# Last pair's query, key, value rows projected early and scaled late in a two-layer perceiver block

### Which function is being tuned?

```python
# L0 cross attention, on the layer-normed x; context is ctx_1024
h   = tanh(txt_proj[:, None, :, :] + feat_proj[:, :, None, :] + b)   # (8, 64, 256, 256)
rho = einsum('bftd,d->bft', h, w) + mask
att = softmax(rho)
txt_h = einsum('bft,btd->bfd', att, ctx)
x = x + tanh(txt_h @ Wcw.T + bcw) * features + tanh(txt_h @ Wcb.T + bcb)
# L0 self attention in blocks of 64 rows, on the layer-normed x
q, k, v = split(x @ W_qkv.T + b_qkv)
x = x + softmax(q k / 4) v @ W_out.T + b_out
# L0 feed-forward, two of eight experts for each row; then L1: memory attention over
summary = windows(ctx) @ ws_w.T          # 16-row windows, stride 8: 32 per batch
qk = summary @ qa_wk.T;  qv = summary @ qa_wv.T
memory = softmax(qa_q qk / 16) qv        # then RMS norms, L1 attention, L1 experts
```

### What does the change do?

The list `SUMS` is packed into the first three pairs, so that the last one holds no context sums. The keys and scores of the memory attention move from tiles 61 and 62 to tiles 50 and 54, with their copies. Queries and keys of the last pair are projected at tile 7 from the normed rows that are already transposed, kept unbiased in `qk0`, and multiplied later by the row factors, which one matmul of ones with a diagonal matrix spreads over all partitions. The value rows are projected before the factors are known, and scaled as they are copied. The softmax of the memory attention is divided at its output (`mscale`) and no longer at its probabilities. Four constants that VectorE built from two tensors at tile 8 are built by one-operand operations or memsets. The exponentials and the transposes of the third pair's scores move from tile 62 behind the loop, and half of the copy after them goes to ScalarE.

```diff
-        SUMS = (9, 12, 13, 15, 18, 20, 22, 30, 34, 36, 38, 45, 50, 52, 54, 56)
+        SUMS = (9, 12, 13, 14, 16, 18, 19, 21, 23, 24, 30, 34, 36, 38, 40, 45)
...
# ScalarE, behind the loop
-                    if n == NQ * PAIRS - 2:
-                        pair_exp(p - 1, slice(0, 4), 2)
+            pair_exp(NQ - 2, slice(0, 4), 2)
...
+            pair_probs_half(NQ - 2, TB[1][1])
             pair_gates(NQ - 1)
-            act.wait_ge(sem("pair_scale"), NQ)
-            act.activation(ln[:, NQ - 1, :], ln[:, NQ - 1, :], ACT.Copy, scale=srow[:, NQ - 1:NQ])\
-               .then_inc(sem("memT_ready"), 1)
...
-                act.activation(vheads[r, :, :, c, :], v_ps[r, :, :, c, :], ACT.Copy).then_inc(sem("vz_ready"), 1)
+                act.activation(vheads[r, :, :, c, :], v_ps[r, :, :, c, :], ACT.Copy, scale=srow[r, NQ - 1:NQ])\
+                   .then_inc(sem("vz_ready"), 1)
...
# TensorE, in the loop
-                    if n == NQ * PAIRS - 3:
+                    if n == SUMS[-1] + 5:
                         memory_keys()
-                    if n == NQ * PAIRS - 2:
-                        pe.wait_ge(sem("h_dve"), (p + 1) * PAIRS)
-                        pair_turn(p - 1, (0, 1))
+                    if n == SUMS[-1] + 9:
                         memory_scores()
...
+                if n == 7:
+                    pe.wait_ge(sem("gates_ready"), 1)
+                    pair_proj(NQ - 1, (0,))
...
# TensorE, behind the loop
-            pair_values(NQ - 2)
-            pair_back(NQ - 2)
-            warm(8, 5)
-            pair_rows(NQ - 1)
-            pair_out(NQ - 2)
-            pe.wait_ge(sem("mem_row"), 4)
+            pe.wait_ge(sem("h_dve"), NQ * PAIRS)
+            pair_turn(NQ - 2, (0, 1))
+            pe.wait_ge(sem("mem_exp"), 1)
...
-            pair_proj(NQ - 1, (0,))
+            pair_values(NQ - 2)
+            pair_proj(NQ - 1, (1,))
+
+            def scale_columns():
+
+                pe.wait_ge(sem("pair_scale"), NQ)
+                pe.matmul(bank[1][:, 0:P], C("ones"), sdiag[:], start=True, stop=True).then_inc(sem("pairT_tr"), 1)
+
+            scale_columns()
+            pair_back(NQ - 2)
             pe.wait_ge(sem("blk_ready1"), 1)
             pe.wait_ge(sem("blkA_ready"), 1)
             pair_scores(NQ - 1)
-            pair_proj(NQ - 1, (1,))
+            pair_out(NQ - 2)
...
# VectorE, constants (tile 8 before, tile 7 after; steps now by memsets ahead of the loop)
-                    link(dve.tensor_tensor(C("tri"), C("tri"), C("ones"), ALU.subtract))
-                    link(dve.scalar_tensor_tensor(out=steps[:], in0=C("iota")[:, 0:4], scalar=P + 0.35, in1=C("ones")[:, 0:4],
-                                                  op0=ALU.mult, op1=ALU.subtract))
-                    link(dve.scalar_tensor_tensor(out=steps[:], in0=C("ones")[:, 0:4], scalar=0.7, in1=steps[:],
-                                                  op0=ALU.mult, op1=ALU.add))
+                    link(dve.tensor_scalar(C("tri"), C("tri"), -1.0, None, ALU.add))
...
-                    dve.tensor_tensor(kblk[:, :, 0], bc(C("ones"), 1, KT), bc(V("bqkv")[:, 4:6], 2, P), ALU.mult)\
-                       .then_inc(sem("gates_ready"), 1)
+                    dve.tensor_scalar(bkm[:], V("bqkv")[:, 2:4], hm2[:, 1:2], None, ALU.mult)
+                    for k in range(KT):
+                        ins = dve.tensor_scalar(kblk[:, k, 0], C("ones"), V("bqkv")[:, 4 + k:5 + k], None, ALU.mult)
+                    ins.then_inc(sem("gates_ready"), 1)
...
# VectorE, behind the loop
+            dve.wait_ge(sem("pairT_tr"), NQ)
+            for i in range(2):
+                xs = slice(3 * i, 3 + i)
+                ins = dve.tensor_tensor(qk2[:, xs], qk0[i], bc(bank[1][:, 0:P], 1, 3 - 2 * i), ALU.mult)
+            ins.then_inc(sem("qk_evac"), 1)
```

More of the change, by code:

```diff
@@ L172, in perceiver @@
         qv = carve(2 * D).rearrange("p (h d) -> p h d", h=2)
+        at[0] = B * T
         mpr = carve(B * NWIN).rearrange("p (b n) -> p b n", b=B)
@@ L212, in perceiver @@
         eps = sb("eps", [P, 1])
+        bkm = sb("bkm", [P, KT])
         std = sb("std", [P, NQ])
@@ L229, in perceiver @@
         msum = sb("msum", [P, B])
+        mscale = msum[:, 0:NQ]
         ca = [0]
@@ L237, in perceiver @@
         ptm = carve_c(NQ, P)
-        lgT = carve_c(P)
+        sdiag = carve_c(P)
         pick = carve_c(NQ, P)
@@ L310, in perceiver @@
         PB = (7, 7)
+        BK = (2, 2, 6, 2)
         VB = (2, 2, 2, 5)
@@ L627, in _, with pair_probs_half @@
             exp_scores(NQ - 1)
-            pair_gates(NQ - 1)
-            act.wait_ge(sem("pair_scale"), NQ)
-            act.activation(ln[:, NQ - 1, :], ln[:, NQ - 1, :], ACT.Copy, scale=srow[:, NQ - 1:NQ])\
-               .then_inc(sem("memT_ready"), 1)
-            act.wait_ge(sem("qk_evac"), NQ)
-            act.activation(kblk[:, :, 1], qk2[:, 2:4], ACT.Copy, scale=hm2[:, 1:2]).then_inc(sem("blkA_ready"), 1)
+            def pair_probs_half(q, at):
+                act.wait_ge(sem("pr_tr"), 2 * q + 2)
+                act.activation(prT2[:, 4:8].rearrange("p x t -> p (x t)"), bank[at][:], ACT.Copy)\
+                   .then_inc(sem("prTA_ready"), 1)
+            pair_probs_half(NQ - 2, TB[1][1])
+            pair_gates(NQ - 1)
+            act.wait_ge(sem("qk_evac"), NQ + 1)
+            for k in range(KT):
+                ins = act.activation(kblk[:, k, 1], qk2[:, 2 + k], ACT.Identity, bias=bkm[:, k:k + 1], scale=hm2[:, 1:2])
+            ins.then_inc(sem("blkA_ready"), 1)
             def rows_norm(l, qs):
@@ L640, in rows_norm @@
                                    scale=rstd[:, q:q + 1]).then_inc(sem("ln_ready"), 1)
-            rows_norm(0, range(NQ - 1))
             act.wait_ge(sem("v_mm0"), NQ)
+            act.wait_ge(sem("pair_scale"), NQ)
             act.wait_ge(sem("pv_pair"), 2 * NQ - 3)
@@ L657, in _ @@
                 act.activation(lnT[:, kt, 0:3 * P], bank[kt][:, 0:3 * P], ACT.Copy).then_inc(sem("memT_ready"), 1)
+            rows_norm(0, range(NQ - 1))
             act.wait_ge(sem("tr_ready"), 2)
@@ L665, in _ @@
             act.wait_ge(sem("mem_mm"), 1)
+            act.wait_ge(sem("mem_row"), 4)
             for q in range(NQ):
                 act.activation(tmp[:, q, :], bank[MB[q // 2]][:, (q % 2) * D:(q % 2 + 1) * D], ACT.Square,
[L668 to L671, removed]
+                               scale=mscale[:, q:q + 1], accum_out=ssq[:, q:q + 1]).then_inc(sem("mem_sq"), 1)
+            for q in range(NQ):
+                ins = act.activation(memn[:, q, :], bank[MB[q // 2]][:, (q % 2) * D:(q % 2 + 1) * D], ACT.Copy,
+                                     scale=mscale[:, q:q + 1])
+                if q % 2 == 1:
+                    ins.then_inc(sem("mem_raw"), 1)
             def last_evac(l):
@@ L855, in pair_proj @@
             def pair_proj(q, parts=(0, 1)):
-                pe.wait_ge(sem("lnT_pair"), q + 1)
+                if q < NQ - 1:
+                    pe.wait_ge(sem("lnT_pair"), q + 1)
                 at_q = slice(q * P, (q + 1) * P)
@@ L906, in pair_values @@
                     pe.wait_ge(sem("prT_ready"), q + 1)
+                    if q == NQ - 2:
+                        pe.wait_ge(sem("prTA_ready"), 1)
                 else:
@@ L927, in pair_back @@
                 for k in range(KT):
-                    ins = pe.transpose(bank[2][:, k * P:(k + 1) * P],
+                    ins = pe.transpose(bank[BK[q]][:, k * P:(k + 1) * P],
                                        orow[:, 4 * k:4 * k + 4].rearrange("p g c e -> p (g c e)"), ident)
@@ L947, in memory_keys @@
                     for kt in range(KT):
-                        ins = pe.matmul(bank[5][:, m * D:(m + 1) * D], qawk[:, kt, m * P:(m + 1) * P], smT[:, kt, :],
+                        ins = pe.matmul(bank[3][:, m * D:(m + 1) * D], qawk[:, kt, m * P:(m + 1) * P], smT[:, kt, :],
                                         start=(kt == 0), stop=(kt == KT - 1))
@@ L1018, in _ @@
                     project_text(p + 1, 11 - jj)
-                if n == 4:
+                if n == 3:
                     pe.wait_ge(sem("v_in"), 16)
@@ L1383, in _ @@
             dve.memset(eps[:], LN_EPS)
+            for t in range(4):
+                dve.memset(steps[:, t:t + 1], P * t + (0.5 if t else -0.5))
             link(dve.memset(wz[:], 0.0))
@@ L1454, in pair_scale @@
                 c = slice(q, q + 1)
-                dve.scalar_tensor_tensor(out=srow[:, c], in0=srow[:, c], scalar=grow[:, c], in1=std[:, c],
-                                         op0=ALU.mult, op1=ALU.mult).then_inc(sem("pair_scale"), 1)
+                ins = dve.scalar_tensor_tensor(out=srow[:, c], in0=srow[:, c], scalar=grow[:, c], in1=std[:, c],
+                                               op0=ALU.mult, op1=ALU.mult)
+                if q == NQ - 1:
+                    link(ins)
+                    ins = dve.tensor_scalar(sdiag[:], W("ident"), srow[:, c], None, ALU.mult)
```

(89 more changed lines are left out.)

35 lines of the change are left out of this document (16 added, 19 removed).

### Where does the old version spend its time?

The page is one execution under the profiler, slowest core; times in us unless marked ns, Lnnn a source line. Parts: engine busy times, 40 slices in busy tenths (PEclk is TensorE's granted clock), DMA queues, the critical chain, the costliest instruction groups (busy, mean ns, idle before and its releaser), DMA issues.

```text
span 584.7 us, 13019 instructions
## 1 busy us (share of the span) xinstructions
PE 503.1 (86%) x5056; PEld 391.0 (67%) x5056; DVE 348.0 (60%) x642; ACT 307.7 (53%) x307; POOL 258.5 (44%) x176
## 2 busy tenths in 40 slices
PE   6665989796999699998879999997497978999993
PEld 6332655363556356656668999996466868999992
DVE  3999979879899969967532433435745621111114
ACT  1996999999999999963230111010121421333330
POOL 1997769877689758833082000006202051000004
PEclk9897999998899979998997999999599898999998
DMA  8600020002000597009925339376400026554113
GB/s 301 262 1 2 1 73 2 2 1 73 1 3 1 168 381 245 1 2 403 417 100 209 114 147 346 124 297 235 153 1 3 2 82 212 195 187 172 36 38 108
DMA packets 25077, 74.57 MB, mean 128 GB/s; under 512 B 1984, under 2 KB 19904, under 8 KB 22208
## 3 DMA queue, kind: packets, MB, share of 16 engines
q0 software_dynamic: 3840, 44.13, 19.8%
q1 hardware_dynamic: 17440, 25.97, 12.7%
q10 hardware_dynamic: 3744, 3.74, 1.9%
HBM read 57.57 MB, written 16.25 MB: 126 GB/s over the span
## 4 chain that ended last, share of the span: by engine, by line
PE 66%; DVE 12%; issue 6%; ACT 6%; POOL 5%; DMA 4%; SPq 0%; POOLq 0%; DVEq 0%; ACTq 0%
PE banks L971 14%; PE banks L1199 10%; PE banks L1238 7%; PE banks L1212 6%; PE banks L1219 6%; PE banks L803 3%; DVE arena_s L1589 3%; ACT arena_a L609 3%; PE banks L776 3%; DVE arena_a L1589 2%; POOL expert_rows L489 2%; PE banks L784 2%; PE banks L862 1%; PE banks L871 1%; DMA x<-x_in 1%
## 5 line engine op out<-in xcount | busy, mean ns | idle before, releaser
L609 ACT ACTIVATE arena_a<-arena_a 128x4096 f32<-128x4096 f32 x31 | 110.7, 3603 | 5.2 <-DVE arena_a L1589 5.2
L609 ACT ACTIVATE arena_s<-arena_s 128x4096 f32<-128x4096 f32 x31 | 110.3, 3603 | 0.0
L1589 DVE TENSOR_TENSOR arena_a<-banks,arena_c 128x2048 f32<-128x2048 f32 x64 | 91.9, 1482 | 14.0 <-PE banks L971 13.7
L455 POOL TENSOR_TENSOR arena_a<-arena_b,arena_c 128x1536 f32<-128x1536 f32 x32 | 88.3, 2767 | 23.7 <-PE banks L971 20.9
L455 POOL TENSOR_TENSOR arena_s<-arena_b,arena_c 128x1536 f32<-128x1536 f32 x32 | 88.5, 2771 | 17.0 <-PE banks L971 16.9
L1589 DVE TENSOR_TENSOR arena_s<-banks,arena_c 128x2048 f32<-128x2048 f32 x64 | 91.4, 1480 | 6.6 <-PE banks L971 6.5
L971 PE MATMUL banks<-arena_a,wz 128*32 128x256 f32 x1024 | 65.0, 398 | 23.3 <-DVEq L1418 13.3
L1747 DVE COPY arena_c<-banks 128x256 f32<-128x256 f32 x26 | 11.0, 425 | 121.2 <-PE banks L1178 118.6
L402 POOL TENSOR_TENSOR token<-mhalf 128x1 f32<-128x1 f32 x14 | 2.6, 187 | 165.7 <-DVE arena_c L1763 120.2
L971 PE MATMUL banks<-arena_s,wz 128*32 128x256 f32 x1024 | 63.2, 389 | 6.4 <-ACT arena_s L609 6.3
L971 PEld LDWEIGHTS banks<-arena_a,wz 128*32 128x32 f32 x1024 | 32.2, 113 | 50.9 <-ACT arena_a L609 19.2
(11 more groups left out here) (299 smaller groups left out, 807.8 us busy)
## 6 DMA issues: line engine op xcount, KB each, us to landing
arena_s<-e_in POOLq DMA_DIRECT2D x4, 2694.0 KB, 10.2
arena_a<-e_in POOLq DMA_DIRECT2D x4, 2694.0 KB, 16.9
arena_s<-e_in POOLq DMA_DIRECT2D x4, 2180.0 KB, 9.1
arena_a<-e_in POOLq DMA_DIRECT2D x4, 2180.0 KB, 8.3
expert_rows<-zeros SPq DMA_DIRECT2D x2, 2560.0 KB, 15.9
expert_out<-zeros SPq DMA_DIRECT2D x2, 2560.0 KB, 19.6
arena_c<-ws_in SPq DMA_DIRECT2D x4, 1024.0 KB, 5.5
expert_out<-arena_c ACTq DMA_DIRECT2D x24, 128.0 KB, 1.7
```

Of the source, the lines that this page charges most:

```text
L455: pool.tensor_tensor(pairs_h[n % AHEAD][:, 1, xs], bc(txs[:, p % 2], 1, 4 - DVE_X), bc(features(p, jj, 1, xs, slice(0, KT)), 3, T), ALU.add)\
L609: act.activation(hj, hj, ACT.Tanh).then_inc(sem("h_tanh"), 1)
L1589: ins = dve.tensor_tensor(h[:, b2, xs], bc(text, 1, nx), bc(features(p, jj, b2, xs, slice(0, KT)), 3, T), ALU.add)
```

### How long did it take before?

| what | value |
|---|---|
| measured, median of 3 runs (range) | 585.91 us (583.82 to 588.33) |
| the profiled execution, its own time | 586.48 us |
| its span, and mean granted TensorE clock | 584.7 us, 0.949 |
| TensorE busy | 503.1 us (86%) |
| VectorE busy | 348.0 us (60%) |
| ScalarE busy | 307.7 us (53%) |
| GpSimd busy | 258.5 us (44%) |
| tanh of one tile, `L609`, x31 in each of two arenas | 3603 ns each |
| context sums, `L803`, 128 matmul records, 8 for each entry of `SUMS` | 32.4 us |
| last reduction of the loop ends | 261.66 us from the start |
| first scatter of rows to experts (`L489`) starts | 292.32 us |

### What was predicted before the run?

ScalarE's tanh was taken to set the loop's pace. Gains of 10 us (constants and loop end), minus 3 in the middle pairs, plus 4 in the tail, gave 11 us, or 575 us, range 570 to 581 us.

### Faster or slower?

The kernel now needs 0.68% more time.

The changed kernel takes 589.85 us (median of 20 runs, 585.47 to 592.32), the kernel before 584.74 us (median of 20, 582.00 to 588.56). The ratio is 1.0068 with a 95% interval of 1.0044 to 1.0093 (the quotient of the two medians is 1.0087): the change makes the kernel 0.7 to 0.9% slower. The profiled execution took 590.21 us, its span is 588.4 us, its mean granted TensorE clock 0.942.

The account below looks back on a forecast made before the run.

Parts of the forecast that it names:

- The cost in the middle pairs: First two stretches of the loop: added context sums on a nearly full TensorE take back about 3 us.
- The way to the other side: Middle pairs: packed sums make TensorE, via four tile buffers ScalarE, late by 8 us or more; 3 us gained, 583 us.
- The constants: Tile 8: VectorE's cheaper constants end ScalarE's 5.24 us idle time, all 5.2 us counted as gained.
- The step that one-operand forms take a fraction of the time: Tile 8: one-operand forms and memsets should take a fraction of VectorE's time, such as 2.40 us for one subtraction.
- The end of the loop: Last pair: four sums of 2.0 us leave, exponentials move behind the tile, loop ends with ScalarE; about 5 us gained.
- The tail: Row factor to first scores shrinks from 6.6 to some 2.5 us, 3.5 gained; earlier value projection adds about 0.5.
- Routing and experts just start earlier.: Stages behind the tail: they only start earlier, with no term of their own in the sum.

### Why was the prediction wrong?

The prediction was 575 us, a gain of 11 us; the kernel became 5 us slower (589.85 against 584.74 us). The main cause is the packing of the context sums into the second and third pair. With that list alone put into the kernel before, the kernel took 589.14 us against 584.55 (ratio 1.0111, 1.0052 to 1.0170); with the whole change but the old places of the sums and memory products it took 578.9 us (ratio 0.9908, 0.9882 to 0.9935). So the change without the packing is worth about 5.7 us, and the packing with the moved memory products costs about 11. Of these 11, 7.7 us show at the loop's end in the traces (257.98 against 265.72 us); the rest shows only behind the first scatter of rows to experts, where the code is the same, and its cause is open.

- **The cost in the middle pairs, taken as about 3 us: this step failed.** From tile 8 to tile 62 ScalarE needed 208.94 us in place of 197.18, 11.8 us more; with the packed list alone it needed 8.5 more. The prediction set three more sums of 2 us against TensorE's 10.5 us of idle time in a 60 us stretch. But 5.5 us of that idle time is a single wait (ended at 145.03 us, before the first tile of the third pair): TensorE may not overwrite the sums of the old pair before VectorE has taken them, and VectorE does this after its adds for four tiles of the new pair. Only an entry at the last tile of a pair can run inside that wait, as the one at tile 15 did in the old list (wait of 2.31 us ahead of the second pair, 3.50 without it). The new list has none at tile 15, 31 or 47; no run tried such places. Seven sums in the second pair, for four, and five in the third used up what was left, and TensorE ran late. VectorE waited for the buffers that TensorE frees (in the loop 19.3 us ahead of its additions into one of the two arenas, and 19.6 with the packed list alone, against 13.7 before), and ScalarE for VectorE. That it is the amount of work shows in a kernel that does half of each sum in the same places: its waits of 1.77 us for weights and 7.27 us at the last pair's start were still there, but VectorE waited 14.0 us in place of 19.3, ScalarE's stalls from tile 8 to tile 62 fell from 12.6 to 4.1 us, the loop ended 9.3 us earlier, and it took 579.36 us. The way to the other side that the prediction named, TensorE and through the buffers ScalarE late by 8 us or more in the middle pairs, is what happened; its price, 583 us, was set too low.
- **The moved memory products, a term that the sum did not have: some 2.8 us.** The finished sums are now copied by VectorE at tile 49 and the memory keys at tile 54, ahead of additions that the tanh needs. At 201.82 us VectorE waited 1.17 us for TensorE's last sum and copied for 0.69 us. In all three kernels with this copy TensorE waited 7.27 us at the last pair's start, in the four without it 5.54; ScalarE's stall there was 3.35 us in the changed kernel and 1.62 with the packed list alone. At 225.16 us VectorE waited 0.87 us for the keys and copied for 0.69, and ScalarE stalled for 1.08 us, which it does not with the list alone. The 8.5 us of the list and these 2.8 are nearly the whole 11.8; no run moved the copies alone.
- **The zero stores are a small part of it.** These 10 MB of stores of zeros follow the last load of weights for the context sums in one queue, and in the new order TensorE is about to need that load. TensorE waited 2.06 us, and its next tile took 2.76 us in place of 1.93. (With the packed list alone it waited 1.87 us, so part of this is in the 8.5 us already.) With the stores held back the stall of 1.61 us that followed on ScalarE was gone and the loop ended 1.6 us earlier.
- **The constants, 5.2 us expected: 3.2 us at tile 8, and none of it at the end of the third pair.** The step that one-operand forms take a fraction of the time failed: the subtraction took 2.15 us, beside 2.40 before, while GpSimd was at work, and the same kind of operation on 128x128 elements takes 0.29 us later in the trace (at 269.95 us), when GpSimd is between two short operations. Only what became memsets was saved (2.60 and 0.84 us before). With the constants alone the kernel took 584.48 us against 584.55. The 2.4 us by which the changed kernel led the one with the packed list alone at tile 8 (47.92 against 50.30 us) were not lost to the loop's pace: it still led by 2.1 us at the start of the third pair, by 1.6 after the wait for weights (173.23 against 174.82 us), and by nothing at the second tile of the last pair (207.49 against 207.36 us), behind the copy at tile 49. With the old places of the sums the start was kept (197.31 us for this tile, 199.59 in the kernel before).
- **The end of the loop, about 5 us: right in size.** From tile 62 to the first work behind the loop it took 8.86 us in place of 13.85. But relieving the last pair of 8 us of sums gave only 3.1 us of it (10.78 us with the packed list alone). TensorE was full there, 18.00 of 18.00 us, yet ScalarE was hardly held up by it until its wait of 3.08 us near the end. Work was taken from where it cost 3 us and put where it cost 8.
- **The tail, 4 us: the mechanism right, 2.4 us measured.** From the row factor to the first scores it took 3.15 us in place of 6.57, which is the 3.5 us expected. But from the loop's end to the first scatter it took 27.75 us in place of 30.19, 2.4 less. The other two kernels with this tail and a loop of another speed took 27.71 and 27.76 us; only the one with the zero stores held back took 26.05, 4.1 less. The difference is TensorE's clock, below.
- **"Routing and experts just start earlier."** The code behind the first scatter of rows to experts is the same, but took 294.9 us in place of 292.4. Over seven traces it took 288.7 to 295.2 us, so this part of the single trace tells nothing of the change, though it holds 2.5 of the 3.7 us by which the profiled executions differ. Whether the change makes a low clock there more likely stays open.

### What carries over to other kernels?

Idle time of an engine in a stretch is not room for work: take off first the waits that the places chosen for the work do not reach (here 5.5 us at the start of a pair), and judge what is left tile by tile against the engine that sets the pace. A full engine whose lateness the buffers still hide costs little; before moving work away from it, look for who waits for it (here 3.08 us), and measure the place where the work would go by moving that alone, which is one line. Look also at what follows the moved work on other engines: a copy that waits for it stands in their program order, and here it held up the additions behind it.

### What did the runs show of the hardware?

One-operand operations of VectorE were nearly as slow beside GpSimd as two-operand ones. The changed kernel's timeline, first GpSimd and then VectorE:

```profile
35.02 2.75 POOL L461 TENSOR_TENSOR arena_s<-arena_b,arena_c 128x1536 f32<-128x1536 f32 x1
```

```profile
35.71 2.15 DVE L1615 TENSOR_SCALAR c_sb<-c_sb 128x128 f32<-128x128 f32 x1
...
269.95 0.29 DVE L1483 TENSOR_SCALAR arena_c<-w_sb,srow 128x128 f32<-128x128 f32 x1
```

The first operation of VectorE began inside GpSimd's 2.75 us addition and ended 0.09 us behind it (37.86 against 37.77; GpSimd's times in a profile are rough). VectorE's large additions, which read PSUM and one SBUF tensor, took 2.88 us for two throughout, GpSimd busy or not. The Trainium skill, page "SBUF — State Buffer", section "SBUF: two separate sides", states an exclusive lock on a pair of ports that VectorE, in a two-port mode or with two SBUF inputs, shares with GpSimd, held for the whole instruction. This trace agrees, with 2.15 us in place of 0.29. By the Trainium skill's page "VectorE: DVE Perf Modes", section "The perf-mode tier table (the rule you actually need)", float32 `tensor_scalar` from SBUF runs at twice the base rate with both ports, so a one-operand form does not escape the lock; the 2.13 us of the run with the constants alone agree.

TensorE's granted clock fell in the tail. Windows of the changed kernel (the columns as above, the clock third from the end):

```profile
266.00:270.00 4.00, 3.31 (x52) 2.39 (x50) 2.98 (x15) 1.51 (x5) 2.52 (x5) 1.00 0.73 253
270.00:274.00 4.00, 1.48 (x24) 1.00 (x28) 3.38 (x12) 1.72 (x4) 1.99 (x3) 1.00 1.00 431
274.00:279.00 5.00, 5.00 (x30) 3.97 (x31) 3.13 (x6) 0.63 (x1) 0.00 (x0) 0.66 1.04 446
```

and of the one with the late zero stores:

```profile
268.00:272.00 4.00, 1.53 (x23) 0.89 (x20) 3.35 (x12) 1.72 (x4) 1.99 (x3) 1.00 0.99 426
272.00:277.00 5.00, 4.07 (x37) 3.21 (x34) 4.31 (x10) 1.75 (x3) 0.00 (x0) 1.00 1.01 427
```

A mean of 0.66 means that part of the stretch ran at the lower of the two levels, 1.2 GHz in place of 2.4: the eight value matmuls of the memory attention took 3.08 us in place of 1.89. Ahead of it TensorE had been busy for 1.48 of 4 us; in the other kernel it had been busy for 1.53 of 4 us and kept the full clock. With the sums and memory products at their old places these matmuls took 2.50 us (mean clock 0.66, 1.50 of 4 us busy ahead of it), and with half of each sum 3.16 us (0.67, 1.52 of 4 us). So the same code met the low clock in three traces of four, and what decides it stays open.

The kernel before met it too, but earlier in the tail:

```profile
266.00:270.00 4.00, 4.00 (x23) 3.77 (x23) 2.86 (x9) 0.51 (x1) 2.01 (x3) 0.68 1.00 431
```

There it had `warm(8, 5)`, eight multiplications of zeros that took 3.06 us from 264.56 us, and the clock was back at 1.00 from 270 us on, ahead of the last pair's scores. The change leaves them out. Whether putting them back into the new tail would keep the value matmuls at full clock was not tested.
